# Routing of each batch moved into the attention loop, with silu computed from tanh

## The chip, the cores and the metric

One Trainium2 chip; the program uses 1 of its 8 cores. The metric is device time in microseconds of one execution, the median of several runs. Engines: PE (TensorE), DVE (VectorE), ACT (ScalarE), POOL (GpSimd) and SP (SyncE, here a DMA queue). Each executes its own list in order; semaphores join them.

## The reference

All in float32, for 16 batches of 256 tokens and 128 channels (4096 tokens):

```
mod = silu(c) @ wmod            -> sa, ca, ga, sb, cb, gb per batch
h = layernorm(x) * (1 + ca) + sa
scores = QK^T/sqrt(8) + Q . rel_table[clip(j - i)]     16 heads of 8
x = x + ga * (softmax(scores) @ V @ Wo + bo)
h = layernorm(x) * (1 + cb) + sb
logits = silu(h @ rw1 + rb1) @ rw2 + rb2               hidden 512, 8 experts
top 2 of 8, softmax of the two logits as weights
out = sum over the two of weight * (silu(h @ w1[e] + b1[e]) @ w2[e] + b2[e])
x = x + gb * out
```

The choice of experts is data: a token's row must be placed with those of the same expert before that expert's matmuls, and placed by rank, so that each expert's rows lie together.

## The kernel before

The program is four blocks one behind the other, with a join of all engines between them: `attention`, `route`, `experts`, `combine`.

**attention** runs over 16 batches `b`, and in each over 8 pairs of heads `p`: 128 steps, written out, so that every wait is for a constant. Each engine has its own `step(b, p)`. For a pair, PE multiplies Q by a table of relative distances (`distances`, line 512, into `psD`), DVE copies that to `stage` (`put_out`, 694), and SP writes it to DRAM and reads it back skewed as `bias` (264 to 276). This is done AHEAD = 5 pairs early. Then PE forms `scores` (524), DVE adds the bias and finds the negated maximum in one instruction per quarter (`maxima`, 741, line 749), ACT takes four exponentials with their sums (`exps`, 408, line 417), PE turns P (eight transposes of 128x128, `turn`, line 543), ACT copies the turned P out of PSUM (`gather`, 421, line 428), and every second step PE weighs V with two pairs (`weigh`, 547). The order on PE in a step is: distances of the pair 5 ahead; transposes of the pair before; scores of the pair after; weighing; one job.

A job is one of eight small tasks per batch, one for each step (`JOB_SLOTS`, line 44): projections `q01`, `q23`, `k01`, `k23` and `v` for the next batch, `nh` (turn of the normalised rows of two batches ahead), and `y`, `t` (output projection and its turn back) for the batch before. All use one PSUM bank, `psM`; the reader is DVE, but ACT for `nh` and `y` (line 434), one step later. Three waits matter later: `scores` waits for the four maxima of the pair before it (526), since `psS` is single; `turn` waits for the exponentials and for the earlier gather (539, 540); `put_out` waits for its distances (697).

POOL makes the stacked low and high parts of Q and K (`stack`, 325), normalises the next rows (`normalise`, 337), widens the inverse sums (361), and splits one piece of the experts' weights per batch (`split_piece`, 342), in that order.

**route** (860) starts when all of x is final. It goes over 8 chunks of 512 tokens: DVE normalises, PE turns, DVE modulates, PE multiplies by `rw1`, ACT takes `Silu` with its bias (982), PE multiplies by `rw2` (1056), the logits are turned back, DVE finds the two largest by eighteen small dependent instructions (`choose`, 1116), PE counts ranks by two matmuls (`rank`, 1019), DVE makes slots (1144), and POOL sends the rows to `slots_d`, one indirect store for 128 rows, eight per chunk (`dispatch`, 961). Then the counts give the fill stores (931 to 937, SP) and the job tables (1195 to 1214); the gate rows are spread by PE and ACT (1076 to 1086, 1002 to 1007).

**experts** (1217) loads per job 384 rows and the weights of its expert, 29 jobs; the first load of rows waits for all indirect stores (1279). **combine** (1435) weighs and adds.

Of the kernel before, what the change touches and what calls it, by code (L numbers as in the profile page):

```python
# [33 lines left out]
AHEAD = 5  # L34
SLOTS = 8
RW = 3 * REL
# [4 lines left out]
REST = slice(4, TT)  # L41

START_JOBS = 7
JOB_SLOTS = ("q01", "q23", "v", "y", "k01", "k23", "nh", "t")
JOBS_OF = {}


def list_jobs():

    count = START_JOBS  # L50
    for b in range(B + 1):
        for p, name in enumerate(JOB_SLOTS):
            of = b - 1 if name in ("y", "t") else b + 2 if name == "nh" else b + 1
            if 0 <= of < B:
                JOBS_OF[b, p] = name, count, of
                count += 1


list_jobs()


def job_no(name, b):

    return JOBS_OF[b, JOB_SLOTS.index(name)][1]


CT = 512
# [16 lines left out]
def program(nc, q, Wq, bq, Wk, bk, Wv, bv, Wo, bo, rel, rw1, rb1, rw2, rb2, w1, b1, w2, b2, c,  # L84
# [3 lines left out]
    with ExitStack() as ctx:  # L88
        def sb(name, shape, dt=FP):
# [14 lines left out]
        b2T = sb("b2T", [128, EXP])  # L104
        ahead = [(rw1_s[:], rw1),
# [7 lines left out]
                  ahead, (rw2_s, rb2T), w1, w2, pairs_d)  # L113
        mixture(nc, X, ident, modT, mv, rstd, rw1_s, rb1T, rw2_s, rb2T, pairs_d, b1T, b2T, out_v)
# [23 lines left out]
def attention(nc, x_v, X, ident, modT, mv, rstd, Wq, bq, Wk, bk, Wv, bv, Wo, bo, rel, c, wmod,  # L138
              ahead, padded, w1, w2, pairs_d):

    ctx = ExitStack()
    with ctx:
# [44 lines left out]
        stage = t("stage", [128, SLOTS, 2, 2, RW])  # L187
# [15 lines left out]

        def pt(name, shape):
            return ctx.enter_context(nc.psum_tensor(name, shape, FP))
# [5 lines left out]
        psM = pt("psM", [128, 512])  # L211

        def sm(name):
# [23 lines left out]
            sm("raw_in"), sm("one_done"), sm("pair_high"), sm("pair_done"), sm("pair_out"))  # L237
        written = [sm(f"written{s}") for s in range(SLOTS)]
# [6 lines left out]
        def _(sp):  # L245
# [18 lines left out]
            def write(b, n):  # L264
                sp.wait_ge(dist_out, PAIRS * b + n + 1)
                past(sp, bias_in[n], 32 * b)
                sp.dma_start(dist_rows[n, :, :, 0:RW],
                             stage[:, n, :, :, :].rearrange("p h q c -> p (h q) c")).then_inc(written[n], 16)
# [19 lines left out]
            for b in range(B):  # L288
# [9 lines left out]
                if b == 1:  # L298
# [9 lines left out]
        def _(pool):  # L308
# [16 lines left out]
            def stack(b, par, i, count):  # L325

                pool.wait_ge(job_done, count + 1)
# [24 lines left out]
            for tile in padded:  # L352
                pool.memset(tile[:], 0.0).then_inc(pads_zero, 1)
            pool.memset(one[:], 1.0).then_inc(one_done, 1)
            pool.wait_ge(one_done, 1)
            for i, count in enumerate((1, 2, 3, 4)):
                stack(0, 0, i, count)
            pool.wait_ge(job_full, 1)
            normalise(1)

# [6 lines left out]
            for b in range(B - 1):  # L367
                if b > 0:
                    widen(b - 1)
                for i in range(2):  # L370
                    stack(b + 1, (b + 1) % 2, i, job_no(JOB_SLOTS[i], b))
                if b < B - 2:
                    if b == 0:
                        pool.wait_ge(rstd_done, 2)
                    pool.wait_ge(job_full, job_no("nh", b - 1) + 1 if b else START_JOBS)
                    normalise(b + 2)
                split_piece(b)
                for i in range(2):
                    stack(b + 1, (b + 1) % 2, 2 + i, job_no(JOB_SLOTS[4 + i], b))
            widen(B - 2)  # L380
            split_piece(B - 1)
            widen(B - 1)

        @block.scalar
        def _(act):
# [45 lines left out]
            def take(name, count, b):  # L431
                act.wait_ge(job_full, count + 1)
                k, shift = (1, modT[:, 0, b:b + 1]) if name == "nh" else (2, gabo[:, b:b + 1])
                act.activation((hT if name == "nh" else yT)[:], psM[:, 0:S], ACT.Identity,  # L434
                               scale=modT[:, k, b:b + 1], bias=shift).then_inc(job_done, 1)

            def rows(b):
# [3 lines left out]

            def step(b, p):
                exps(b, p)
                if p == 2 and b > 0:
                    rows(b - 1)
                job = JOBS_OF.get(before(b, p))
                if job and job[0] in ("nh", "y"):
                    take(*job)
                if (b, p) > (0, 0):
                    gather(*before(b, p))  # L450

            for b in range(B):
# [4 lines left out]
            gather(B - 1, PAIRS - 1)  # L457
            act.wait_ge(var_done, 3)
            act.activation(rstd[:, EARLY], mv[:, EARLY, 1], ACT.Sqrt).then_inc(sqrt_done, 1)
            rows(B - 1)  # L460
            take(*JOBS_OF[B, 3])

        @block.tensor
        def _(pe):
# [23 lines left out]
            def job(name, count, b, par, bank):  # L488

                if name == "nh":  # L490
                    pe.wait_ge(nrm_done, b + 1)
                    for k in range(2):
                        mm = pe.transpose(bank[:, 128 * k:128 * k + 128], nrm[:, k, :], ident[:])
                elif name == "v":
                    for k in range(JB):
                        mm = pe.matmul(bank[:, 128 * k:128 * k + 128], hT[:, 128 * k:128 * k + 128],
                                       Wv_s[:], start=True, stop=True)
# [3 lines left out]
                elif name == "t":  # L501
                    for k in range(2):
                        mm = pe.transpose(bank[:, 128 * k:128 * k + 128], yT[:, 128 * k:128 * k + 128], ident[:])
# [6 lines left out]
                mm.then_inc(job_full, 1)  # L510

            def distances(b, par, p, bank):

# [1020 lines left out]
```

## Time and profile before

| | us |
|---|---|
| median of 3 runs | 789.5 (785.27 to 791.19) |
| the profiled execution's own time | 787.46 |
| its span, first to last instruction | 785.7 |
| mean granted TensorE clock | 0.921 |
| busy: PE, weight load | 660.8, 476.7 |
| busy: DVE, ACT, POOL | 571.0, 592.0, 378.3 |
| moved by DMA | 172.18 MB, mean 219 GB/s |

```profile
PE   4499999999999999999999868996329999999500
DVE  5996789898999899889998667764106665666327
ACT  2178899999999999999999955552109888888432
POOL 2543555455545645464545110777702556555614
PEclk9788999999999999999999989998559999999955
```

The span in 40 slices of 19.6 us; a digit is the busy share in tenths (PEclk: the granted clock). Slices 3 to 23 are the attention loop, 24 to 29 the routing and its end, 30 to 38 the experts, the last two the combine. Busy shares over the whole span average over these, so the views by stretch below are the ones to read.

### The profile page before, as it was taken

What the parts mean: (1) busy time and instruction counts of PE and PEld (TensorE: products, weight loads), DVE (VectorE), ACT (ScalarE), POOL (GpSimd) and SP (SyncE); (2) the same over time, 40 slices, a digit from 0 to 9 for tenths busy, and PEclk for the clock granted to TensorE, in tenths of its full rate; (3) what the DMA queues carried; (4) which work ended last, traced back from release to release, by engine and by line L of the source; (5) the groups of instructions that cost most, each with busy time, mean ns of one, the idle gap of its engine ahead of it and who ended that gap; (6) DMA issues with size and microseconds to landing.
All of it is one profiled execution on the core that took longest, in us unless ns stands there. A gap on an engine that the chain in (4) does not pass through costs nothing. (4 is left out here: it accounts for less than half of the span.)

```text
span 785.7 us, 16946 instructions
## 1 busy us (share of the span) xinstructions
PE 660.8 (84%) x4706; PEld 476.7 (61%) x4706; DVE 571.0 (73%) x2074; ACT 592.0 (75%) x1727; POOL 378.3 (48%) x388
## 2 busy tenths in 40 slices
PE   4499999999999999999999868996329999999500
PEld 3266666666666667666666534553318999999500
DVE  5996789898999899889998667764106665666327
ACT  2178899999999999999999955552109888888432
POOL 2543555455545645464545110777702556555614
PEclk9788999999999999999999989998559999999955
DMA  5859889889898889988989700111346888888256
GB/s 164 256 178 288 221 256 299 279 259 283 274 308 273 263 269 287 280 279 263 307 270 282 230 11 4 52 54 51 135 140 200 276 281 278 264 266 293 72 143 178
DMA packets 189426, 172.18 MB, mean 219 GB/s; under 512 B 18115, under 2 KB 175588, under 8 KB 189334
## 3 DMA queue, kind: packets, MB, share of 16 engines
q1 hardware_dynamic: 184070, 162.54, 67.5%
q0 software_dynamic: 4832, 8.44, 3.1%
q8 instruction: 38, 0.62, 0.3%
q14 instruction: 54, 0.44, 0.2%
q10 hardware_dynamic: 432, 0.14, 0.1%
HBM read 97.94 MB, written 74.63 MB: 220 GB/s over the span
## 5 line engine op out<-in xcount | busy, mean ns | idle before, releaser
L417 ACT ACTIVATE P<-NS,nmax 128x256 f32<-128x256 f32 x512 | 254.3, 506 | 14.6 <-DVE nmax L749 11.5
L749 DVE CUSTOM_DVE_ANT_0 NS<-psS,bias 128x256 f32<-128x256 f32 x512 | 186.1, 420 | 28.6 <-PE psS L532 20.8
L543 PE MATMUL psT<-ident,P 128*128 128x128 f32 x1024 | 143.2, 284 | 4.1 <-ACT PT L428 3.9
L428 ACT ACTIVATE PT<-psT 128x512 f32<-128x512 f32 x256 | 136.7, 587 | 6.4 <-PE psT L543 6.4
L1297 POOL DMA_INDIRECT results_d<-y,row_u x87 | 86.0, 989 | 91.7 <-ACT y L1316 73.4
L543 PEld LDWEIGHTS psT<-ident,P 128*128 128x128 f32 x1024 | 112.6, 144 | 18.5 <-ACT P L417 5.3
L699 DVE COPY stage<-psDist 128x768 f32<-128x768 f32 x126 | 118.9, 944 | 2.6 <-PE psDist L520 2.6
L417 ACT ACTIVATION_READ_ACCUMULATOR P<-NS,nmax 128x1 f32 x512 | 100.7, 197 | 0.0
L1414 DVE TENSOR_TENSOR FL<-F,FH 128x384 fp32r<-128x384 f32 x116 | 61.9, 555 | 50.7 <-ACT FH L1330 50.7
L1322 ACT ACTIVATE F<-psH,b1T 128x384 f32<-128x384 f32 x116 | 66.2, 583 | 21.5 <-PE psH L1373 21.0
L966 POOL DMA_INDIRECT slots_d<-rows,slot_u x64 | 61.6, 962 | 42.6 <-DVE slot_u L1152 23.4
L508 PE MATMUL psM<-hT,Wqk 128*128 128x256 f32 x248 | 72.9, 419 | 3.3 <-ACT yT L434 3.3
L332 POOL TENSOR_TENSOR part<-xqk,lowQ 128x512 fp32r<-128x512 f32 x32 | 33.3, 1040 | 83.8 <-DVE xqk L690 83.7
L532 PE MATMUL psS<-Kst,Qst 32*128 32x256 f32 x512 | 65.6, 334 | 8.5 <-DVE nmax L749 8.3
L555 PE MATMUL psO<-PT,V 128*32 128x256 f32 x1024 | 69.9, 391 | 0.7 <-ACT PT L428 0.7
L690 DVE TENSOR_SCALAR xqk<-psM,bqk 128x256 f32<-128x256 f32 x124 | 54.2, 479 | 19.1 <-PE psM L508 19.0
L332 POOL TENSOR_TENSOR part<-xqk,lowK 128x512 fp32r<-128x512 f32 x32 | 33.3, 1040 | 66.7 <-DVE xqk L690 66.4
L520 PE MATMUL psDist<-Tst,Qst 32*128 32x192 f32 x504 | 60.0, 316 | 2.0 <-DVE stage L699 2.0
L520 PEld LDWEIGHTS psDist<-Tst,Qst 32*128 32x128 f32 x504 | 38.2, 187 | 36.0 <-issue 30.7
L1330 ACT ACTIVATE FH<-F 128x384 fp32r<-128x384 f32 x116 | 58.1, 532 | 0.0
L532 PEld LDWEIGHTS psS<-Kst,Qst 32*128 32x128 f32 x512 | 38.9, 187 | 31.1 <-issue 18.3
L508 PEld LDWEIGHTS psM<-hT,Wqk 128*128 128x128 f32 x248 | 44.7, 200 | 19.5 <-issue 6.8
(222 smaller groups left out, 1186.0 us busy)
## 6 DMA issues: line engine op xcount, KB each, us to landing
dist_d<-stage SPq DMA_DIRECT2D x128, 384.0 KB, 4.2
bias<-dist_d SPq DMA_DIRECT2D x256, 192.0 KB, 3.3
wUp<-pairs_d SPq DMA_DIRECT2D x29, 512.0 KB, 4.5
wDown<-pairs_d SPq DMA_DIRECT2D x29, 512.0 KB, 5.0
pairs_d<-pair SPq DMA_DIRECT2D x16, 512.0 KB, 3.1
x<-slots_d SPq DMA_DIRECT2D x29, 193.5 KB
raw<-in_L_ffn_w_dram SPq DMA_DIRECT2D x16, 256.0 KB, 3.6
y<-results_d SPq DMA_DIRECT2D x16, 256.0 KB, 5.1
```

The lines of the kernel that those rows point to most:

```text
L332: then(pool.tensor_tensor(part[:], xqk[:, i, :, :], rep(low[:], 1, 2).broadcast_to([128, 2, S]), ALU.mult))
L417: act.activation(P[:, p % 2, h, q, :], NS[:, p % 2, h, q, :], ACT.Exp, scale=-1.0, bias=nmax[:, p % 2, k:k + 1], accum_out=lsum[:, b % 2, ...
L428: act.activation(PT[:, (p // 2) % 2, 2 * (p % 2) + h, :], psT[:, h, :], ACT.Copy)\
L508: mm = pe.matmul(bank[:, S * n:S * n + S], w[:, 128 * g:128 * g + 128], hT[:], start=True, stop=True)
L520: mm = pe.matmul(bank[:, h, S * q:S * q + RW], Qst[at, par, g, 128 * q:128 * q + 128], Tst[at, q, :], start=True, stop=True)
L532: mm = pe.matmul(psS[:, h, S * q:S * q + S], Qst[at, par, g, 128 * q:128 * q + 128], Kst[at, par, g, :], start=True, stop=True)
L543: mm = pe.transpose(psT[:, h, S * k + 128 * q:S * k + 128 * q + 128], P[:, p % 2, h, q, 128 * k:128 * k + 128], ident[:])
L555: mm = pe.matmul(psO[32 * a:32 * a + 32, 0:S], V[:, par, k, g, a, :, :].rearrange("p c d -> p (c d)"), PT[:, g % 2, a, S * k:S * k + S], s ...
L699: dve.tensor_copy(stage[:, p, :, :, :], bank[:].rearrange("p h (q c) -> p h q c", q=2)[:, :, :, 0:RW])\
L749: dve.tensor_tensor_reduce(NS[:, p % 2, h, q, :], psS[:, h, S * q:S * q + S], bias[:, p, h, q, :], 1.0, 3e38, ALU.add, ALU.min, nmax[:, p ...
L1297: pool.indirect_dma_start(out=results_d, out_offset=bass.IndirectOffsetOnAxis(ap=row_u[:, j, k:k + 1], axis=0), in_=y[:, j % 2, k, :], in_ ...
L1322: act.activation(F[:, k, :], psH[:, k % 2, 0:ET], ACT.Silu, bias=b1T[:, bass.ds(e, 1), k:k + 1].rearrange("p a k -> p (a k)"))\
```

## The change

The block `route` is gone; what is left of it, the counts, fills, job tables and gate rows, is the block `tables`. Everything else of the routing is done per batch in the attention's steps, which go on for LAST = 5 further rounds of 8 steps without attention work. For batch r: x is final and its moments are taken in round r+1; POOL renormalises, PE turns, and the two router jobs (`u01`, `u23`) run in round r+2; `logits` and its turn (`rows`) in r+3; the choice (DVE the maxima, POOL the keys, masks and counts) and `rank` in r+4; slots and the four indirect stores in r+5.

There are now two lists of jobs: `M_SLOTS` in `psM`, up to two jobs in a step, and `X_SLOTS` in `spare`, the columns 384 to 511 of `psD`'s two banks, which the distances leave free since they are packed side by side. `t` moved from the first list to the second. As the spare columns share banks with the distances, `put_out` waits for the step's spare job, and a spare job for the put_out before. The distances of a pair, now 6 ahead, are issued inside `scores`, two after each two score matmuls, on the other two quarters of the rows. PE's order in a step becomes: transposes of the pair before; scores of the pair after with distances of the pair 6 ahead; spare job; weighing; job in psM. `stage` has 4 buffers instead of 8. ACT gets, per batch, four Identity and four Tanh passes of 128x256 and a copy; POOL the product of z and th. silu(u) = 0.5 (z + z tanh(u/2)) with z = u + bias; the 0.5 is in rw2, and z and z*th go to the logits as two accumulated matmuls. The router weights are loaded in batch 0 instead of 1. POOL gets an inverse square root as a power with one Newton step in place of ACT's Sqrt.

```diff
-AHEAD = 5
+AHEAD = 6
 SLOTS = 8
+STAGES = 4
+RINGS = 4
+LAST = 5
+M_SLOTS = ((("q23", 1),), (("k01", 1),), (("k23", 1),), (("logits", -3), ("v", 1)),
+           (("y", -1), ("nh", 2)), (("u01", -2),), (("u23", -2),), (("q01", 2),))
+X_SLOTS = ((), (), (), (("turn", -2),), (("back", -2),), (("rows", -3),), (("t", -1),), (("rank", -4),))
+BY_ACT = ("y", "nh", "u01", "u23", "back")
```

POOL's order in a round b is now `keys(b-4, 0)`, stack 0, `widen(b-1)`, `mix(b-3, 1)`, stack 1, `knock_out(b-4)`, `normalise_again(b-2)`, stack 2, `normalise(b+2)`, `keys(b-4, 1)`, stack 3, `count(b-4)`, `send(b-5)`, `split_piece(b)`, `fill_rows(b-2)`, `mix(b-2, 0)`. `mix` is the product of z and th, half a batch in each; `send` the four indirect stores. The new longer ones:

```diff
+            def normalise_again(r):
...
+                then(pool.tensor_scalar(var2[:], mv2[:, :, 1], EPS, None, ALU.add))
+                then(pool.tensor_tensor(rstd2[:], var2[:], power[:], ALU.pow))
+                then(pool.tensor_tensor(tmp2[:], rstd2[:], rstd2[:], ALU.mult))
+                then(pool.tensor_tensor(tmp2[:], tmp2[:], var2[:], ALU.mult))
+                then(pool.tensor_scalar(tmp2[:], tmp2[:], -0.5, 1.5, ALU.mult, ALU.add))
+                then(pool.tensor_tensor(rstd2[:], rstd2[:], tmp2[:], ALU.mult))
+                then(pool.tensor_tensor(n2[:], X[:, at, :], mv2[:, :, 0:1].broadcast_to([128, 2, E]), ALU.subtract))
+                pool.tensor_tensor(n2[:], n2[:], rep(rstd2[:], 2, E), ALU.mult).then_inc(norm2_done, 1)
...
+            def mix(r, half):
+                pool.wait_ge(m_act, so_far(M_DONE, r + 2, 5 + half)[2])
+                at = slice(2 * half, 2 * half + 2)
+                pool.tensor_tensor(th[:, at, :], z[:, at, :], th[:, at, :], ALU.mult).then_inc(mix_done, 1)
```

ACT, the readers of `u01` and `u23`, and PE:

```diff
+                    for k in range(2):
+                        n = 2 * ("u01", "u23").index(name) + k
+                        at = slice(S * k, S * k + S)
+                        act.activation(z[:, n, :], psM[:, at], ACT.Identity, bias=rb1T[:, n:n + 1])
+                        i = act.activation(th[:, n, :], psM[:, at], ACT.Tanh, bias=rb1h[:, n:n + 1], scale=0.5)
...
+            def scores(b, p, of=None, at_step=None):
                 g, a0 = p // 2, 2 * (p % 2)
                 past(pe, max_done, 4 * (PAIRS * b + p))
                 if p % 4 == 0:
                     pe.wait_ge(stack_done, 4 * b + p // 4 + 3)
+                if of:
+                    b2, p2 = of
+                    pe.wait_ge(dist_out, PAIRS * b2 + p2)
+                    spare_taken(*at_step)
...
                 for q in range(2):
                     for h in range(2):
                         at = slice(32 * (a0 + h), 32 * (a0 + h) + 32)
...
+                    for h in range(2 if of else 0):
+                        at = slice(32 * (2 - a0 + h), 32 * (2 - a0 + h) + 32)
+                        mm = pe.matmul(psD[:, h, RW * q:RW * q + RW], Qst[at, b2 % 2, p2 // 2, 128 * q:128 * q + 128],
+                                       Tst[at, q, :], start=True, stop=True)
+                if of:
+                    mm.then_inc(dist_done, 1)
...
             def step(b, p):
-                later = shifted(b, p, AHEAD)
-                if later[0] < B:
-                    pe.wait_ge(dist_out, PAIRS * b + p + AHEAD)
-                    distances(later[0], later[0] % 2, later[1], psD)
...
+                if (0, 0) < (b, p) <= (B, 0):
                     turn(*before(b, p))
...
+                    scores(*after, later if later[0] < B else None, (b, p))
+                for name, of in X_OF.get((b, p), ()):
+                    past(pe, dist_out, min(PAIRS * b + p + AHEAD, STEPS))
+                    spare_taken(b, p)
+                    extra(name, of)
```

DVE, its step (`pick` is one of the four maxima of the choice; `take_extra` reads the spare columns):

```diff
             def step(b, p):
...
+                if b < B:
+                    maxima(b, p)
+                if routed and p in (0, 4):
+                    pick(route_r, 0 if p == 0 else 3)
+                if meant and p == 7:
+                    moments_again(mean_r)
+                if 0 <= b - 5 < B and p == 0:
+                    slots(b - 5, 0)
...
+                        take(name, of, psM, int(name == "v")).then_inc(m_dve, 1)
+                if p == 0 and 0 < b <= B:
                     inverses(b - 1)
...
+                n = PAIRS * b + p + AHEAD
+                if n < STEPS:
+                    past(dve, x_full, so_far(X_DONE, b, p)[0])
+                    put_out(n, psD)
+                if p == 2 and 0 < b <= B:
                     context(b - 1)
+                for name, of in X_OF.get((b, p), ()):
+                    if name not in BY_ACT:
+                        dve.wait_ge(x_full, X_DONE[b, p][0] + 1)
+                        take_extra(name, of)
+                if routed and p in (1, 2):
+                    pick(route_r, p)
```

## Rows read from the trace of the kernel before

**Rows 1.** View by windows: busy us of each engine, instructions, granted clock, DMA
```profile
144.00:336.00 192.00, 189.98 (x1652) 130.23 (x1651) 173.44 (x653) 186.75 (x623) 98.71 (x97) 1.00 0.91 280
...
457.90:583.80 125.90, 85.92 (x313) 47.03 (x313) 63.45 (x315) 45.07 (x69) 63.74 (x74) 0.82 0.19 65
583.80:754.70 170.90, 151.30 (x870) 139.55 (x870) 93.21 (x203) 130.00 (x290) 86.04 (x87) 0.95 0.70 225
```

**Rows 2.** View of line 757, the whole span
```profile
L757 DVE RECIPROCAL linv<-lsum x16: 341/344/350, 67.4 to 456.0; 128x32 f32<-128x32 f32 x16
```

**Rows 3.** PE in order of time: start, us, operation, out<-in, count
```profile
244.89 1.07 PE L555 MATMUL psO<-PT,V 128*32 128x256 f32 x16
245.89 1.13 PE L508 MATMUL psM<-hT,Wqk 128*128 128x256 f32 x4
246.95 0.47 PE L520 MATMUL psDist<-Tst,Qst 32*128 32x192 f32 x4
247.35 1.09 PE L543 MATMUL psT<-ident,P 128*128 128x128 f32 x8
248.37 0.50 PE L532 MATMUL psS<-Kst,Qst 32*128 32x256 f32 x4
248.80 0.44 PE L493 MATMUL psM<-ident,nrm 128*128 128x128 f32 x2
249.17 0.47 PE L520 MATMUL psDist<-Tst,Qst 32*128 32x192 f32 x4
```

**Rows 4.** DVE in order of time, 428 to 431 us
```profile
428.34 0.42 DVE L749 CUSTOM_DVE_ANT_0 NS<-psS,bias 128x256 f32<-128x256 f32 x1
...
429.72 0.95 DVE L699 COPY stage<-psDist 128x768 f32<-128x768 f32 x1
430.59 0.42 DVE L749 CUSTOM_DVE_ANT_0 NS<-psS,bias 128x256 f32<-128x256 f32 x1
```

**Rows 5.** PE and DVE in order of time, 265 to 267 us
```profile
265.37 0.47 PE L520 MATMUL psDist<-Tst,Qst 32*128 32x192 f32 x4
...
265.88 0.96 DVE L699 COPY stage<-psDist 128x768 f32<-128x768 f32 x1 [0.16 <-PE psDist L520]
```

**Rows 6.** Groups of lines, 144 to 336 us: busy, mean ns, idle before and its releasers
```profile
L417 ACT ACTIVATE P<-NS,nmax 128x256 f32<-128x256 f32 x241 | 119.7, 507 | 3.2 <-DVE nmax L749 3.1
...
L428 ACT ACTIVATE PT<-psT 128x512 f32<-128x512 f32 x120 | 64.0, 587 | 2.0 <-PE psT L543 2.0
L699 DVE COPY stage<-psDist 128x768 f32<-128x768 f32 x60 | 56.5, 942 | 1.2 <-PE psDist L520 1.2
...
L332 POOL TENSOR_TENSOR part<-xqk,lowQ 128x512 fp32r<-128x512 f32 x15 | 15.6, 1040 | 33.0 <-DVE xqk L690 33.0
...
L434 ACT ACTIVATE hT<-psM,modT 128x256 f32<-128x256 f32 x8 | 4.4, 544 | 0.0
```

**Rows 7.** PE in order of time, 26 to 27 us
```profile
26.16 0.36 PE L520 MATMUL psDist<-Tst,Qst 32*128 32x192 f32 x2
...
26.37 0.27 PE L520 MATMUL psS<-Tst,Qst 32*128 32x192 f32 x2
```

**Rows 8.** Groups of lines, 445 to 575 us
```profile
L966 POOL DMA_INDIRECT slots_d<-rows,slot_u x64 | 61.6, 962 | 42.6 <-DVE slot_u L1152 23.4 <-issue 19.2
...
L943 POOL MEMSET fill<- 128x3 f32 x1 | 0.2, 209 | 0.1
```

**Rows 9.** The seam in order of time, 550 to 584 us
```profile
550.77 9.12 SPq L936 DMA_DIRECT2D slots_d<-fill  x8
...
568.71 0.96 POOL L966 DMA_INDIRECT slots_d<-rows,slot_u  x1 [0.30 <-issue]
575.93 1.49 SPq L1273 DMA_DIRECT2D wUp<-pairs_d  x2
...
583.84 0.90 PE L1353 MATMUL psX<-ident,x 128*128 128x128 f32 x3 [26.74 <-DMA x<-slots_d]
```

**Rows 10.** ACT in order of time, 36 to 38 us
```profile
36.73 1.28 ACT L417 ACT_TABLE_LOAD   x1
```

More of the change, by code:

```diff
@@ L138, in attention @@
 def attention(nc, x_v, X, ident, modT, mv, rstd, Wq, bq, Wk, bk, Wv, bv, Wo, bo, rel, c, wmod,
-              ahead, padded, w1, w2, pairs_d):
+              ahead, rw1_s, rb1T, rw2_s, rb2T, w1, w2, pairs_d, rows, slot_u, v1, v2, earlier, ones,
+              slots_d, sent):
     ctx = ExitStack()
@@ L440, in rows, with back @@
                 act.activation(lrow[:], psO[:, S:2 * S], ACT.Copy).then_inc(lrow_done, 1)
+            def back(r):
+                past(act, sent[r % RINGS], 64 * (r // RINGS))
+                act.activation(rows[:, 0, r % RINGS, :, 0:E], spare, ACT.Copy).then_inc(x_act, 1)
             def step(b, p):
[L443 to L452, printed above, removed]
+                if b < B:
+                    exps(b, p)
+                if p == 2 and 0 < b <= B:
+                    sums(b - 1)
+                at = before(b, p)
+                for name, of in M_OF.get(at, ()):
+                    if name in BY_ACT:
+                        act.wait_ge(m_full, M_DONE[at][0] + 1)
+                        take(name, of)
+                if (0, 0) < (b, p) <= (B, 0):
+                    gather(*at)
+                for name, of in X_OF.get((b, p), ()):
+                    if name in BY_ACT:
+                        act.wait_ge(x_full, X_DONE[b, p][0] + 1)
+                        act.wait_ge(dist_out, min(PAIRS * b + p + AHEAD + 1, STEPS))
+                        back(of)
+            for b in range(B + LAST):
                 if b == 1:
@@ L456, in _ @@
                     step(b, p)
[L457 to L461, printed above, removed]
         @block.tensor
@@ L775, in step @@
             def step(b, p):
-                maxima(b, p)
-                job = JOBS_OF.get(before(b, p))
-                if job and job[0] not in ("nh", "y"):
-                    take(job[0], job[1], job[2], job[2] % 2, psM)
-                if p == 0 and b > 0:
-                    inverses(b - 1)
-                later = shifted(b, p, AHEAD)
-                if later[0] < B:
-                    put_out(*later, psD)
-                if p == 2 and b > 0:
-                    context(b - 1)
+                route_r, mean_r = b - 4, b - 1
@@ L857, in mixture, with tables @@
         combine(nc, X, results_d, p1, p2, gbB, y_sent, out_v)
-def route(nc, X, ident, modT, mv, rstd, rw1_s, rb1T, rw2_s, rb2T, slots_d,
-          p2, gbB, firstrow, expert, rows, slot_u, fill, sent, filled):
+def tables(nc, ident, modT, v1, v2, earlier, ones, slots_d, p2, gbB, firstrow, expert, fill, filled):
     with ExitStack() as ctx:
@@ L1062, in _ @@
-            turn(0, 0)
-            for c in range(3):
-                step(c, c % 2)
-            with pe.Fori(1, CHUNKS // 2 - 1) as m:
-                step(2 * m + 1, 1)
-                step(2 * m + 2, 0)
-            step(CHUNKS - 1, 1, last=True)
-            turn_logits(CHUNKS - 1)
-            rank(CHUNKS - 1, 1)
-            pe.wait_ge(slotted, CHUNKS)
-            pe.matmul(psR[:, 0:EXP], ones[:], earlier[:, 1, CK, :], start=True, stop=True)\
-                .then_inc(counted, 1)
+            pe.wait_ge(totalled, 1)
@@ L1076, in _ @@
+            pe.matmul(psR[:, 0:EXP], ones[:], total[:], start=True, stop=True).then_inc(counted, 1)
             pe.transpose(psL[0:B, 0:E], modT[:, 5, :], ident[:]).then_inc(gate2, 1)
```

687 lines of the change are left out of this document (351 added, 336 removed).

## The prediction

> **What bounds the kernel now.** I read the windows by stage first, then the groups of the attention loop, then one batch of it in order of time, then the seam between loop and experts. Three stretches matter [rows 1]. In the steady attention loop (144 to 336 us) PE is busy 189.98 of 192 us, ACT 186.75, DVE 173.44, POOL 98.71. Between the loop's last context gather (457.9) and the first matmul of an expert (583.8) lie 125.9 us, in which no compute engine passes 68%: this is what the change goes after. The experts (170.9 us) and the combine behind them keep their code; I take both unchanged.
>
> The loop's period is read from the reciprocal that stands once per batch: sixteen of them from 67.4 to 456.0 [rows 2], 25.9 us each; in the window of 192 us, 241 exponentials at 32 per batch are 7.53 batches, 25.5 us each [rows 1, 6]. PE alone explains it. From start to start of its groups [rows 3] it gives distances 0.40 us, eight transposes 1.02, scores 0.43, weighing 1.00, a Q or K projection 1.06, a pair of transposes 0.37. Per batch that is 8 x 1.85 + 4 x 1.00 + 4 x 1.06 + 2.3 for five small jobs like nh (v, y, nh, t, the spread of the sums) = 25.3. ACT's busy time is 24.8 per batch (186.75 / 7.53). So two engines are full, and DVE has a tenth to spare.
>
> **What leaves.** The routing stage, and with it most of the 125.9 us.
>
> **What stays behind the loop.** First the drain, iterations 16 to 20, which POOL runs in order and nothing else fills. An indirect store takes it 0.96 + 0.30 us [rows 8], four per batch 5.05. A product of 128x512 takes 1.04 (th by z, half a batch) [rows 6]; a small instruction 0.2 to 0.3 with its wait, as the 0.21 us memset [rows 8]. Renormalising is six small ones and two of 128x256, 2.6 us; the masks, keys and counts of a batch some twelve small ones, 2.5, and four trips to DVE's maxima, 1.5. Iterations 16 and 17 come to 15 each, 18 to 10.5, 19 to 9.5, 20 to 5: 55 us, begun 4 us before the last gather, as DVE's last maxima end that early. So 51 (40 to 60). Inside the loop the sends of a batch lie beside other engines' work; here nothing covers them.
> Then the end of the block: before, 6.3 us from POOL's last store to the next block's first transfer (569.67 to 575.93) [rows 9]. Then the tables: 2.6 us up to the counts, the eight fill stores by SP 9.1 us [rows 9], 0.6 to the next block: 12.3. Then 9, of which the trace shows 7.9 from the first weight load to the first expert matmul [rows 9], and 1 is register loads. Sum 51 + 6.3 + 12.3 + 9 = 79, against 125.9: **47 us gained**.
>
> **What the loop pays, engine by engine.**
> PE gets per batch two router jobs of 1.06 (the Q/K shape) = 2.1; logits, eight matmuls of 32 columns of weights, the weighing's shape, 1.0; three more pairs of transposes 1.1; the ranks, four short instructions, 0.5. Together 4.7. Scores and distances become one group D: 0.83 as they stand, less if the loads overlap. The only place where groups on different row quarters follow each other is the start, where the distances of pairs 0 and 1 finish together in 0.48 us [rows 7], as long as one group alone. I take D = 0.69: eight weight loads at 0.065 plus the pause of 0.17 before a group; bounds 0.45 and 0.83. PE: 25.3 + 4.7 - 8 x 0.14 = 28.9.
> The Trainium skill, page "TensorE: Matmul & The Clock Gate", section on packing small matmuls, says that matmuls in distinct row groups run concurrently; the start agrees (0.48 for two groups), and by it alone D would be about 0.45 and the result 794 us. I keep 0.69, since in the loop the four score matmuls in two row groups still take 0.43 [rows 3].
> ACT gets eight passes of 128x256 (z and tanh) at 0.45 to 0.54 [rows 6], 3.6 to 4.4, and the rows' copy, 0.4: 28.8 to 29.6. That Exp and Tanh need no table load between them is not in this trace; rival D prices it.
> DVE gets h2T and logitT (0.5 each), ten small ones of 0.2, two moments: 3.2; it was at 23.0, so 26.3. POOL: 13.1 + 13 = 26. SP issues no more than before; the four stores per batch (66 KB each) are small beside 6 MB of distances.
>
> **The new wait** decides, not these sums. Before, the distances of a step were issued ahead of the transposes and scores, so put_out never waited (the stage copies: 1.2 us idle in all [rows 6]). Now they sit inside `scores`, which waits for the four maxima of the same step; put_out stands on DVE between those maxima and the next. This closes a ring: maxima 1.38 [rows 4], 0.14 to PE, group D until DVE may read 0.77 (before 0.51 for one group [rows 5], plus four loads), stage copy 0.87 [rows 4]: 3.16 us per step, more than ACT's 3.0 (four exponentials at 0.49 from start to start, two gathers 1.06). In steps 3 to 7 the new job on the spare columns comes before put_out too: +0.43, and its reader (h2T 0.48, logits 0.2, X 0.38, ranks 0.25) before the next maxima.
> PE has its own sum per step (D + job + weighing + transposes), and neither carries slack over, as scores start when both are there. Two worked out: step 3 has on PE D 0.69, turn 0.37, weighing 1.00, logits and v 1.64, transposes 1.02 = 4.72, and on the ring 3.16 + 0.43 + 0.48 = 4.07; step 4 has on PE 0.69 + 0.37 + y and nh 1.00 + 1.02 = 3.08, and on the ring 3.16 + 0.43 = 3.59. The larger of the two, pairs 0 to 7:
> 0: ring 3.36 (the projection of Q and the reciprocal push the copy). 1: PE 4.04. 2: ring 3.74 (context, a maximum). 3: PE 4.72 (turn, weighing, logits and v). 4: ring 3.59. 5: PE 4.14. 6: ring 3.97. 7: PE 4.27. Together **31.8 us per batch** against 25.5.
> Loop: batch 0 30 us, batch 1 (no routing yet) 28, batches 2 and 3 30.5 and 31.5, eleven at 31.8, the last 29.5 = 499 us from the first maximum to the last gather, against 420.5 (37.4 to 457.9): +79; one more distance and projection ahead of it +1.5.
> **Sum:** 787.5 (the profiled execution) - 47 + 80.5 = 821. That execution is 2 us under the median of 789.5; I leave 821 as the median.
>
> **Rivals.**
> A. ACT alone sets the pace. If the ring is shorter than I make it and steps even each other out, the loop runs at ACT's floor, 28.7. Then the batches are 30, 27, 28, 28.5, eleven of 28.7, 28 = 457: +36.7 + 1.5 - 47 = **779 us**, faster. For it: all sums of engines lie at or under 29.6. Against: in the trace before PE does no evening out; each of its steps is as long as its own groups [rows 3]. It decides under 29.3 us per batch; there the gain is gone. Chance 0.2, those of its cases included in which the drain is also 10 us shorter.
> B. The ring at its short end, all of it overlapping as at the start [rows 7]: D 0.48, readable after 0.5. Each step is 0.25 less: 29.8 per batch, 27 us in all, **794**: no difference. Chance 0.17.
> C. More than I forecast, because router steps collide. In pairs 6 and 7 ACT does exps 2.0, four router passes 1.8, gather 1.06 = 4.9 us, while the transposes of that step wait for the gather's first half. Lag 0.9 + 0.6, and POOL's in-order list (26 of 31.8 us, with unpriced powers) may hold a maximum 1 us: 34.3 per batch, **854**. Chance 0.15.
> D. A table load at each turn between Exp and Tanh: four per batch at 1.28 us, the load before the first exponential [rows 10], +5 per batch or more: **890**. Chance 0.05. The Trainium skill, "ScalarE: Activation LUTs", section on table sets, puts both into one set; no row here shows it.
> That the routing is still serial behind the loop is excluded: only iterations 16 to 20 lie there.
>
> **Chances.** Forecast (800 to 840) 0.43, A 0.2, B 0.17, C 0.15, D 0.05. One percent of 789.5 is 8 us, about what a measurement tells from no change: under 781.6 is faster, over 797.4 slower. A is almost all faster; B mostly same; the rest slower: 0.2, 0.16, 0.64. Range 775 to 855: below lies two fifths of A (0.08), above half of C and all of D (0.12). The forecast's own range is 800 to 840.
>
> **What would show it.** Reciprocals about 31.8 us apart from batch 4 on; stage copies idle about 0.7 us each behind PE's distances; distances starting within the scores' group; PE busy under 92% and ACT about 90% in the loop, so no engine full. No table load after the first exponential. From last gather to first expert matmul about 79 us, with twenty of POOL's stores in it, four per 10 to 15 us. Reciprocals under 29.3 us apart make it wrong in sign; over 33 point to C, and then the transposes wait for the gathers in pairs 6 and 7. A drain under 40 us means POOL's small instructions were priced too high.

## The result, and the profile after

The changed kernel takes **959.3 us** (median of 10 runs, 955.6 to 965.4) against 788.4 (10 runs of the kernel before beside it, 785.3 to 792.8): the ratio is **1.216, interval 1.213 to 1.220**, 171 us slower. The forecast was 821 with a range of 775 to 855: the direction is right, four fifths of the loss were not foreseen.

The slices of the changed kernel (23.9 us each) answer to those of the time and profile section:

```profile
PE   4678877877658585766758585857533499999900
DVE  5878867865648474655747474653111166666518
ACT  2277888877658675856757675867111388888713
POOL 2545446748466484847557484836773045556534
PEclk9578999999798797969788797978555599999965
```

In the loop (slices 2 to 27) no engine reaches 9, and every second slice or so all of them dip together. That is a common wait, not a full engine. By windows (the columns of [rows 1]), steady loop and tail:

```profile
200.00:500.00 300.00, 206.35 (x1784) 144.10 (x1782) 181.11 (x710) 200.72 (x644) 188.56 (x308) 0.86 0.56 174
664.80:753.20 88.40, 32.28 (x152) 21.82 (x152) 12.83 (x60) 10.65 (x25) 47.39 (x107) 0.52 0.18 60
```

PE is busy for 69% where it was for 99%. The reciprocals, which answer to [rows 2]:

```profile
L999 DVE RECIPROCAL linv<-lsum x16: 341/344/344, 76.1 to 662.3; 128x32 f32<-128x32 f32 x16
```

Their mean distance is 39.1 us, in the steady part (294.8 to 551.6, six batches) 42.8. The difference of the spans, 957.0 - 785.7 = 171.3, splits at these marks: up to the first reciprocal +8.7; first to last +197.6; from there to the first expert matmul (90.9 instead of 127.8) -36.9; the rest +1.9.

What the engines wait for in 200 to 500 us (us in total, times, longest):

```profile
DVE stage L942 <- DMA dist_d<-stage: 77.3, 8, 10.5
POOL key L451 <- DVE v L1016: 75.3, 7, 11.8
PEld psS L748 <- DVE nmax L991: 69.6, 32, 8.8
ACT P L571 <- DVE nmax L991: 69.3, 21, 9.5
```

Four waits of nearly the same length: PE and ACT wait for DVE's maxima, POOL for DVE's pick, and DVE for a write of distances out of `stage`. So the question goes to SP, which issues that write. Its own waits, the changed kernel in the same window and then the kernel before (144 to 336):

```profile
SPq L340 <- POOL pair L399: 141.5, 7, 20.9
```

```profile
SPq L286 <- POOL pair L347: 22.4, 7, 3.8
```

One batch of the changed kernel in order of time, first SP's queue, then POOL, then DVE:

```profile
342.59 0.36 SPq L321 DMA_DIRECT2D dist_d<-stage  x1
343.22 1.04 SPq L330 DMA_DIRECT2D bias<-dist_d  x2
365.21 0.35 SPq L340 DMA_DIRECT2D pairs_d<-pair  x1
366.14 0.85 SPq L321 DMA_DIRECT2D dist_d<-stage  x1
```

```profile
356.89 0.20 POOL L472 TENSOR_TENSOR earlier<-earlier,both 128x8 f32<-128x8 f32 x1
357.62 1.12 POOL L487 DMA_INDIRECT slots_d<-rows,slot_u  x1 [0.52 <-issue]
...
361.57 0.96 POOL L487 DMA_INDIRECT slots_d<-rows,slot_u  x1 [0.31 <-issue]
362.56 1.27 POOL L397 TENSOR_TENSOR pair<-raw,one 128x512 fp32r<-128x512 f32 x1
363.91 1.27 POOL L399 TENSOR_TENSOR pair<-raw,pair 128x512 fp32r<-128x512 f32 x1
```

```profile
370.28 0.96 DVE L942 COPY stage<-psDist 128x768 f32<-128x768 f32 x1 [10.18 <-DMA dist_d<-stage]
```

SP's list for a round begins with `store_piece(b - 1)`, which waits for POOL's `split_piece(b - 1)`; the round's writes and reads of distances stand behind it. POOL now does `split_piece` at the end of its round, behind the choice and the four indirect stores. So SP issues nothing between 344.3 and 365.2 us. DVE fills the four buffers of `stage`, then stands 10.2 us until the write issued at 366.14 has read one. Neither the store nor the split has changed in cost. The waits close a circle, so the delay is not made up: POOL, whose round ends at 366.9 us, waits 11.1 us before its next `keys`, until DVE has come to the pick behind its own stall.

### The profile page after: what moved, and what is told of

Same layout as the page of the kernel before. It is cut to its first block and busy times, and to the rows that moved or that the text cites. A ratio compares the mean times of both kernels' runs of the same rounds, so it can differ in the third digit from the quotient of the medians.

```text
span 957.0 us, 18348 instructions
## 1 busy us (share of the span) xinstructions
PE 656.9 (69%) x4994; PEld 491.5 (51%) x4994; DVE 557.2 (58%) x1999; ACT 611.3 (64%) x1810; POOL 534.1 (56%) x821
## 5 line engine op out<-in xcount | busy, mean ns | idle before, releaser
L766 PE MATMUL psT<-ident,P 128*128 128x128 f32 x1024 | 147.9, 292 | 7.5 <-ACT PT L582 7.0
L748 PE MATMUL psS<-Kst,Qst 32*128 32x256 f32 x512 | 68.7, 348 | 120.5 <-DVE nmax L991 120.5
L766 PEld LDWEIGHTS psT<-ident,P 128*128 128x128 f32 x1024 | 129.2, 152 | 28.9 <-issue 13.4
L748 PEld LDWEIGHTS psS<-Kst,Qst 32*128 32x128 f32 x512 | 41.1, 198 | 148.9 <-DVE nmax L991 138.5
L571 ACT ACTIVATION_READ_ACCUMULATOR P<-NS,nmax 128x1 f32 x512 | 97.7, 191 | 0.0
L451 POOL TENSOR_SCALAR key<-logit,v 128x8 f32<-128x8 f32 x64 | 19.1, 310 | 133.3 <-DVE v L1016 133.3
L689 PE MATMUL psM<-hT,Wqk 128*128 128x256 f32 x244 | 81.8, 466 | 4.3 <-ACT th L598 2.3
L781 PE MATMUL psO<-PT,V 128*32 128x256 f32 x1024 | 81.6, 444 | 0.7 <-ACT PT L582 0.7
L1370 ACT ACTIVATE F<-psH,b1T 128x384 f32<-128x384 f32 x116 | 66.2, 584 | 19.5 <-PE psH L1421 18.9
L689 PEld LDWEIGHTS psM<-hT,Wqk 128*128 128x128 f32 x244 | 49.7, 226 | 25.6 <-issue 13.2
L677 PE MATMUL psM<-h2T,rw_s 128*128 128x256 f32 x128 | 41.2, 451 | 28.4 <-issue 28.4
```

The source lines that it names most:

```text
L571: act.activation(P[:, p % 2, h, q, :], NS[:, p % 2, h, q, :], ACT.Exp, scale=-1.0, bias=nmax[:, p % 2, k:k + 1], accum_out=lsum[:, b % 2, ...
L689: mm = pe.matmul(bank[:, S * n:S * n + S], w[:, 128 * g:128 * g + 128], hT[:], start=True, stop=True)
L748: mm = pe.matmul(psS[:, h, S * q:S * q + S], Qst[at, b % 2, g, 128 * q:128 * q + 128], Kst[at, b % 2, g, :], start=True, stop=True)
L766: mm = pe.transpose(psT[:, h, S * k + 128 * q:S * k + 128 * q + 128], P[:, p % 2, h, q, 128 * k:128 * k + 128], ident[:])
L781: mm = pe.matmul(psO[32 * a:32 * a + 32, 0:S], V[:, par, k, g, a, :, :].rearrange("p c d -> p (c d)"), PT[:, g % 2, a, S * k:S * k + S], s ...
L1370: act.activation(F[:, k, :], psH[:, k % 2, 0:ET], ACT.Silu, bias=b1T[:, bass.ds(e, 1), k:k + 1].rearrange("p a k -> p (a k)"))\
```

## Experiments

**Take SP's wait out of the way of the distances.** The store and the load are moved in SP's list behind a round's seventh write and the read behind it; POOL stays as it is.

```diff
             for b in range(B):
-                if b > 0:
-                    store_piece(b - 1)
-                load_piece(b)
+                if b == 0:
+                    load_piece(0)
                 for n in range(PAIRS):
                     write(b, n)
...
+                    if n == 6 and b > 0:
+                        store_piece(b - 1)
+                        load_piece(b)
```

> The changed kernel, with one thing moved: SP stores the split piece of the round before and loads the next one after the seventh pair of a round, not ahead of its first write. Theory S (SP stands behind POOL's split, which the change put last in POOL's round; meanwhile no distances are written, and the copy into 4 stage buffers waits): the 10 us wait of the stage copies once per batch goes, reciprocals 32 to 33 us apart instead of 42.8, total 835 to 855. Rival P (POOL's list is too full, and its keys, counts and sends set 42.8 us by themselves): 950 to 960. Rival T (the writes of distances themselves have become slow beside the indirect stores): 950 to 960, with the stage copies still waiting 10 us for a transfer.

Measured: **843.8 us** (842.4 to 848.0), 1.070 of the kernel before (1.064 to 1.076). A placement in one queue's list is worth 115 us of the 171. SP's waits for POOL's piece are gone from 200 to 400 us. What it has now, and the reciprocals of its early and late batches:

```profile
SPq L321 <- DVE stage L944: 93.6, 48, 4.5
SPq L330 <- DMA dist_d<-stage: 7.5, 7, 2.4
```

```profile
L1001 DVE RECIPROCAL linv<-lsum x5: 341/342/344, 75.1 to 198.6; 128x32 f32<-128x32 f32 x5
...
L1001 DVE RECIPROCAL linv<-lsum x4: 341/344/354, 462.4 to 550.0; 128x32 f32<-128x32 f32 x4
```

SP waits for data, as it should. Mean distance 31.7 us, from 198.6 to 462.4 (eight batches) 33.0, in the last three 29.2. The eight are not alike: four take 31.9 or 32.0 us at a granted TensorE clock of 1.00, the other four 33.4 to 34.6 us at 0.95 to 0.90. So about 1 us of the 33.0 goes with the clock. This kernel is called the **repaired kernel** below.

**Deeper staging instead.**

```diff
-STAGES = 4
+STAGES = 8
```

> The changed kernel with 8 stage buffers instead of 4, as before the change. If the depth of the stage alone were the cause, as good as the moved SP work: 835 to 855. Theory S: DVE's copies no longer wait, but SP still stands some 20 us a round and the skewed reads stand with it; the bias of the next batch's first pair then comes late and the maxima wait for it, 5 to 8 us per batch instead of 10: 890 to 935. Rival P: 950 to 960.

Measured: 959.4 us (958.4 to 959.6), nothing gained: the expectation was wrong. In 200 to 400 us:

```profile
DVE NS L991 <- issue: 43.0, 5, 9.9
```

The stall of 10 us has only moved from the copy to the maxima. The profile names no releaser for them; I read it as the wait for `bias`, since SP, which waits up to 21.2 us for the piece here too, issues its next reads at 370.8 to 372.4 us, such a read lands 3.3 us later (median), and the maximum starts at 375.9. More buffers do not help when SP issues no reads for 20 us, since the bias runs at most 6 pairs ahead. The halved `stage` is not the cause.

**Move POOL's split instead.** The changed kernel, with

```diff
                     normalise(b + 2)
+                if b < B:
+                    split_piece(b)
                 if 0 <= b - 4 < B:
                     keys(b - 4, 1)
...
                     send(b - 5)
-                if b < B:
-                    split_piece(b)
```

> The changed kernel with POOL's split of the weights put back ahead of the second keys, the fourth stack, the count and the four sends of its round; SP as in the changed kernel. Those come to 0.8 + 2.3 + 1.3 + 5.1 = 9.5 us. Theory S: SP is let go 9.5 us earlier, the wait of the stage copies falls from 10 us per batch to under 2, total 840 to 870. Rivals P and T: 950 to 960, as POOL has the same amount of work.

Measured: 874.1 us (872.1 to 875.5), ratio 1.106 (1.101 to 1.111), slightly above the expected range. Its waits in 200 to 400 us:

```profile
DVE kmax L1016 <- POOL key L454: 22.5, 6, 3.8
...
SPq L340 <- POOL pair L399: 63.8, 6, 10.7
```

Both sides are seen: SP still waits up to 10.7 us, which its slack covers as far as the stage copies go (none waits for a transfer any more), and the split's 2.6 us now stand in front of the keys, for which DVE waits up to 3.8 us. Moving the waiting instruction was better than hurrying what it waits for.

**The same fault alone, in the kernel before.** `split_piece(b)` behind the last two stacks:

```diff
-                split_piece(b)
                 for i in range(2):
                     stack(b + 1, (b + 1) % 2, 2 + i, job_no(JOB_SLOTS[4 + i], b))
+                split_piece(b)
```

> The kernel before, with POOL's split of the weights moved behind the last two stacks of its round; no routing moved, 8 stage buffers and 5 pairs ahead as they are. Theory S: the fourth stack ends about when pair 7 begins, the split 2.6 us later; only then does SP store the piece and write the distances of the next batch's first pair, whose bias needs 4.2 + 3.3 us more and comes 6 to 8 us late, once per batch: 31 to 33.5 us per batch, total 870 to 910. Rival (a POOL instruction that nobody computes with is off the path; a wait of SP is hidden by 8 buffers): 786 to 794.

Measured: **1023.1 us** (1016.8 to 1026.9), 1.291 (1.284 to 1.298). The kind of the expectation was right, its size far off (230 us lost against 80 to 120). In 200 to 400 us:

```profile
200.00:400.00 200.00, 148.95 (x1100) 99.53 (x1100) 116.38 (x427) 127.30 (x412) 66.61 (x65) 0.78 0.55 171
```
```profile
SPq L286 <- POOL pair L347: 78.0, 5, 15.6
```
```profile
DVE NS L749 <- issue: 44.8, 4, 11.9
```

The period is 40.8 us (reciprocals from 78.5 to 690.3). Per batch 11 us are the stall; some 4 more are left, in a stretch whose granted clock is 0.78 instead of 1.00. The clock is not separated from the rest.

**The fault and the repair together.** To see whether the queue is the whole of it, this kernel got SP's store and load moved as well; and the kernel before got that move alone.

> The kernel before, with POOL's split_piece behind the last two stacks of a round (which alone took it to 1023 us) and, with it, SP's store and load of the experts' piece moved from the head of a round to behind the read that follows its seventh write. Theory S (what cost the 235 us was SP standing in its list behind POOL's late piece, with the writes and reads of distances queued after it): SP then finds the piece done, the reciprocals fall back from 40 to about 26 us per batch, and the time is 785 to 805. Rival P (the late split itself disturbs POOL's stacks or the port shared with DVE, whatever SP does): the stacks stay late and at least 60 us of the loss stay, 850 or more.

> The kernel before with only SP's store and load moved behind the read after its seventh write of a round. There SP waits for POOL's piece 3.8 us per batch, with 5 pairs of slack ahead of the scores, and the stage copies wait 1.2 us in all, so by theory S there is nothing left to gain: 780 to 792, no difference. The rival, that the 3.8 us of SP cost the loop something, gives up to 20 us: 770 to 780.

Measured on one chip, the kernel before at 791.0: both edits **783.4** (779.2 to 784.8), ratio 0.990 (0.987 to 0.993); SP's move alone **781.6** (779.8 to 785.1), ratio 0.989 (0.985 to 0.993). The late split costs nothing that can be measured once SP doesn't stand in front of the distances (783.4 and 781.6 have overlapping ranges): all of the 231 us (1023.1 against 792.5 beside it) came through the queue, and rival P falls. And the kernel before had a little of the same fault, in a batch that the steady window doesn't show. DVE's reciprocals, the kernel before, then with SP's move alone:

```profile
67.40 0.35 DVE L757 RECIPROCAL linv<-lsum 128x32 f32<-128x32 f32 x1
99.16 0.34 DVE L757 RECIPROCAL linv<-lsum 128x32 f32<-128x32 f32 x1
```
```profile
67.34 0.35 DVE L759 RECIPROCAL linv<-lsum 128x32 f32<-128x32 f32 x1
93.46 0.34 DVE L759 RECIPROCAL linv<-lsum 128x32 f32<-128x32 f32 x1
```

5.6 us come from the second batch alone (31.8 against 26.1). There SP of the kernel before issues the router's loads and the piece, 80.4 to 86.8 us, ahead of the next write of distances, after 10.7 us of waits for POOL's piece in 37 to 140 us (none in the other kernel, where the router's loads stand ahead of a write as well, 78.3 to 84.2 us), and one maximum waits, by my reading for its bias:

```profile
97.44 0.42 DVE L749 CUSTOM_DVE_ANT_0 NS<-psS,bias 128x256 f32<-128x256 f32 x1 [2.54 <-issue]
```

That shows 2.5 of the 5.6; the granted clock over 67.4 to 144 us is 0.94 in the one and 1.00 in the other, and how the rest splits I can't tell. By the last reciprocal the lead is 7.3 us (448.7 against 456.0). The time lies in the expected range, but the argument for it, that nothing was left to gain, looked only at the steady part. This kernel is **1.1% faster (interval 0.7 to 1.5%)**; with the one that has both edits it is the fastest of the study, and has nothing of the change in it.

**What sets the repaired kernel's period?** First the ring: its distances issued by themselves ahead of the transposes.

```diff
+                later, after = shifted(b, p, AHEAD), shifted(b, p, 1)
+                if later[0] < B:
+                    past(pe, dist_out, PAIRS * b + p + AHEAD)
+                    spare_taken(b, p)
+                    distances(PAIRS * b + p + AHEAD, psD)
                 if (0, 0) < (b, p) <= (B, 0):
                     turn(*before(b, p))
-                later, after = shifted(b, p, AHEAD), shifted(b, p, 1)
                 if after[0] < B:
-                    scores(*after, later if later[0] < B else None, (b, p))
+                    scores(*after)
```

> The variant with SP's work later (843.8 us, 31.9 us per batch), with the distances issued by themselves ahead of the transposes, as before the change; the spare jobs stay behind the scores. Ring theory: put_out still waits for the spare job in pairs 3 to 7, so that only pairs 0 and 2 gain 0.1 to 0.4 us, while PE pays 0.4 us for a group of its own in each step that it bounds (1, 3, 5, 7): 31.5 to 33, total 838 to 860. Rival (distances inside scores are what costs the loop 6 us per batch): 27 to 29 us per batch, 760 to 800.

Then the spare jobs (the loop over `X_OF`) ahead of the transposes as well:

> As the last, and the spare jobs too are issued ahead of the transposes, so that put_out waits for nothing that stands behind the scores. Ring theory: no step is bound by the ring any more; PE's own work, 25.3 + 4.7 = 30.0 us per batch, and waits for POOL's rows in pair 3 and for ACT in pairs 6 and 7 remain: 30 to 31.5 us per batch, total 812 to 838. Rival (PE's wait for ACT's router passes and for POOL set the period, not the ring): 840 to 855.

And in the kernel before, its distances moved behind the scores:

```diff
-                if later[0] < B:
-                    pe.wait_ge(dist_out, PAIRS * b + p + AHEAD)
-                    distances(later[0], later[0] % 2, later[1], psD)
                 if (b, p) > (0, 0):
                     turn(*before(b, p))
...
                     scores(after[0], after[0] % 2, after[1])
+                if later[0] < B:
+                    pe.wait_ge(dist_out, PAIRS * b + p + AHEAD)
+                    distances(later[0], later[0] % 2, later[1], psD)
```

> The kernel before with one edit: PE issues the distances of a step behind the scores instead of ahead of the transposes; no routing is moved, and neither the number of buffers nor of pairs ahead changes. It measures the ring alone (maxima, scores and distances, stage copy, next maxima). Ring theory: a step is at least 1.38 + 0.14 + 0.94 + 0.87 = 3.33 us, with PE's own longer steps kept: 28.1 us per batch instead of 25.5, total 820 to 835. Rival (full engines set the pace, the order within a step does not): 786 to 792.

Measured, in this order: 847.6 us (846.6 to 849.1; ratio 1.071), as the ring theory expected; 854.5 (852.3 to 859.0; ratio 1.078), where the rival expected it; and 810.4 (808.1 to 810.8; ratio 1.025, 1.020 to 1.030), between the two. The stage copies, in 200 to 400 us of the repaired kernel (the one with distances first has 33.2 us idle in the place of 33.6, behind the same jobs), of the one with the spare jobs first too, and in 144 to 336 us of the last:

```profile
L944 DVE COPY stage<-psDist 128x768 f32<-128x768 f32 x50 | 47.6, 953 | 33.6 <-PE psDist L715 10.5 <-PE psDist L706 9.2 <-PE psDist L699 6.5
```
```profile
L948 DVE COPY stage<-psDist 128x768 f32<-128x768 f32 x48 | 45.4, 945 | 21.2 <-PE psDist L706 8.1 <-PE psDist L699 6.9 <-PE psDist L715 5.4
```
```profile
L699 DVE COPY stage<-psDist 128x768 f32<-128x768 f32 x57 | 54.6, 958 | 25.9 <-PE psDist L520 25.8
```

The ring is real where PE is full: 0.45 us per copy instead of 0.02 [rows 6], 27.1 us per batch instead of 25.9. In the repaired kernel the copies idle 0.67 us each, as forecast, but behind the spare jobs (lines 699 to 715), not behind the distances, so freeing the distances gains nothing: its steady batches take 32.6 us at a granted clock of 1.00, where the repaired kernel's at that clock take 31.9. With the spare jobs freed too, the idle time goes to other places: PE waits 11.1 us for POOL's normalised rows and ACT 23.2 us for the transposes. That part of the ring theory fell. This kernel's granted clock is 0.93 in 200 to 400 us, so its time shows the order of the jobs and the clock together.

**ACT's router passes.** The repaired kernel without the four z passes per batch (the router then computes something else).

```diff
-                        act.activation(z[:, n, :], psM[:, at], ACT.Identity, bias=rb1T[:, n:n + 1])
```

(POOL then squares the tanh, and the logits take it twice.)

> The changed kernel with SP's store and load moved (843.8 us, 31.9 us per batch), and without the four Identity passes that give z: only the tanh is taken, squared by POOL and used twice in the logits, so that the router computes something else. ACT has 2.0 us less per batch (four passes of about 0.5), all of it in pairs 6 and 7; PE, DVE and POOL have the same work. If the period of 31.9 is what the prediction made it, ring and PE step by step, pairs 6 and 7 do not hang on these passes: 31.4 to 31.9 per batch, 835 to 843. Rival A' (ACT's router passes in pairs 6 and 7 hold back the exponentials and thereby the transposes): half to all of the 2.0 us is gained, 29.9 to 30.9 per batch, 810 to 827.

> The changed kernel with SP's store and load moved and without the z passes (818 us; the router computes something else), and with the distances issued by themselves ahead of the transposes, as in the kernel before. With the z passes this order did not help (847.6 against 843.8). If ACT's passes had been hiding the ring, it shows now: group D at 0.43 instead of 0.4 + 0.43 costs PE 3 us per batch more, but the copies to stage no longer wait for it, and the period falls by 0.5 to 1.5 us, 795 to 810 us. Rival: the ring is no limit in either kernel, PE only gets longer: 816 to 830.

Measured: **818.4 us** (814.3 to 820.1), ratio 1.034 (1.030 to 1.038), 30.2 us per batch on average; and 830.5 (829.8 to 835.7; ratio 1.052) with the distances first. So the rival A' is right: of 2.0 us less on ACT, 1.5 per batch come off on average, 25 us in all. In the steady part it is 33.0 to 30.9, 2.1 us: 1.0 between batches at a granted clock of 1.00 in both kernels (31.9 to 30.9), the rest goes with the clock, as no batch there falls below 1.00 any more. The second edit again gains nothing and costs 12 us, as its rival said; that this is PE's longer list is argued, not shown (the steady batches grow by 1.0 us, the list by 3). Pairs 6 and 7 of the repaired kernel show how ACT's passes hold PE, first PE and then ACT:

```profile
356.04 1.10 PE L679 MATMUL psM<-h2T,rw_s 128*128 128x256 f32 x4 [1.59 <-issue]
```
```profile
355.46 0.48 ACT L600 ACTIVATE th<-psM,rb1h 128x256 f32<-128x256 f32 x1
```

The second router job needs the single bank `psM`, which ACT empties in four passes behind four exponentials. The label "issue" hides that: PE starts 0.1 us after the last tanh has ended. The transposes queue behind it.

**The drain on DVE.** The repaired kernel; for the last four batches DVE does the whole choice instead of passing keys and masks to POOL and back.

```diff
+HERE = B - 4
...
-                if 0 <= b - 4 < B:
+                if 0 <= b - 4 < HERE:
                     keys(b - 4, 0)
...
+                if routed and route_r >= HERE and p == 2:
+                    choose_here(route_r)
```

> The variant with SP's work later (843.8 us), in which DVE does the whole choice of the last four batches, whose choice falls behind the loop; POOL keeps renormalising, products, copies and stores. If the drain is POOL's list in order, POOL has 2.9 us and four trips to DVE less in each of four rounds, 15 to 20 us in all: 824 to 830. Rival (the drain is the chain of the last batch through the lists' fixed rounds, whoever works): 840 to 846.

Measured: 834.8 us (830.6 to 836.3), ratio 1.053 (1.048 to 1.058): 9 us less, about half, between the two expectations. POOL has less to do, but then waits for ACT's tanh passes (11.6 us in five waits between 552 and 605 us), so I take neither the list nor the chain to set the drain alone.

## Why the prediction was wrong, point by point

**The step that failed** is the sentence "SP issues no more than before; the four stores per batch (66 KB each) are small beside 6 MB of distances." It counts what is issued and not what each entry waits behind: SP's wait for POOL's piece was put at nothing. The order of POOL's round was listed in full ahead of the prediction, with `split_piece` behind `send`, but who waits for it was not asked, though the trace of the kernel before shows that wait (22.4 us in seven times, the longest 3.8). In its place the runs showed SP standing up to 20.9 us a round in front of the writes and reads of distances, and DVE 10.2 us behind it. Undoing it alone takes away 115 us of the 171, and no rival held it: C had a maximum held by POOL, for 1 us.

The rest is read on the repaired kernel, 843.8 us, against the forecast of 821 (own range 800 to 840). That this comes near is in part luck, as the points show.

- **Loop +80.5.** Measured +95.9 (last gather 553.8 against 457.9). The steady period was 33.0 against 31.8, of which about 1 us goes with the clock, a term that the prediction did not have. The first reciprocal came 7.7 us later where 1.5 was allowed. In a batch at a granted clock of 1.00 (scores from 330.43 to 362.36) the steps from pair 0 on took 3.03, 3.54, 3.43, 5.08, 4.07, 3.99, 4.37, 4.42, together 31.9. The longest step is step 3, as predicted. But steps 0, 1, 2 and 5 are 0.15 to 0.50 us shorter than forecast and the other four 0.15 to 0.48 longer: the sum is right by errors that cancel, and the next points show whose.
- **D = 0.69 was wrong; it is 0.43.** Eight matmuls on four quarters of the rows, start to start, in the changed kernel:

```profile
337.87 0.39 PE L748 MATMUL psS<-Kst,Qst 32*128 32x256 f32 x2
337.88 0.47 PE L754 MATMUL psDist<-Tst,Qst 32*128 32x192 f32 x4
338.09 0.28 PE L748 MATMUL psS<-Kst,Qst 32*128 32x256 f32 x2
338.30 1.13 PE L689 MATMUL psM<-hT,Wqk 128*128 128x256 f32 x4
```

  Four score matmuls alone took 0.43 before [rows 3]: the distances ride along at no cost. The Trainium skill's rule ("TensorE: Matmul & The Clock Gate", Part 3, packing small matmuls), which I set aside, is borne out by these rows. PE's sum is then 25.3 + 4.7 - 8 x 0.40 = 26.8 per batch, further from a bound than I had it.
- **The new wait.** Right that `put_out` stands in a cycle, wrong which member counts: the spare job (my +0.43), not D.
- **ACT** was taken as a sum (28.8 to 29.6; busy 28.4 in that batch) and not as a place. Rival C named the place, pairs 6 and 7, though there it is the second router job that waits for ACT to empty `psM`, with the transposes queued behind it; the z passes alone cost 1.5 us per batch.
- **Tail 79.** Measured 88.4 in the changed kernel: drain 62.3 (664.8 to the last store's end at 727.1) against 51; block end 5.6 against 6.3; tables 12.4 against 12.3; to the first expert matmul 8.0 against 9. The drain's iterations 17 to 20 took 18.9, 12.6, 10.9 and 5.0 where I had 15, 10.5, 9.5 and 5. The stores were priced right and the small instructions too low: a key or a mask is two instructions, 0.60 us together, where I had one of 0.2 to 0.3, and the power 0.72:

```profile
685.20 0.72 POOL L434 TENSOR_TENSOR rstd<-var,power 128x2 f32<-128x2 f32 x1
...
691.94 1.12 POOL L487 DMA_INDIRECT slots_d<-rows,slot_u  x1 [0.52 <-issue]
```

  In the repaired kernel the same stretch is 84.5 us, so the routing's move gives back 41 of the 47 us forecast.
- **Rival D** falls: the changed kernel's last table load before the experts is the one at 38.27 us, ahead of the first exponential. The Trainium skill ("ScalarE: Activation LUTs", on table sets) has Exp and Tanh in one set, and the trace agrees.

Open: the repaired loop without the z passes still takes 30.9 us per steady batch, all at a granted clock of 1.00, 4.1 over PE's sum. PE waits there for DVE's maxima (8.1 us in 200 to 400 us), the reader of V (6.7) and POOL's rows (6.1); how the 4.1 split is not shown. Open too is why the clock falls in some batches of the repaired kernel and not in others.

## What to carry to other kernels

When a step is moved to another place in an engine's list, look for who waits for its result, and in whose list that waiter stands in front of what: here a 0.35 us store that nothing in the loop needed held up the distances for 20 us. On an in-order queue put an entry that waits for slow data, not needed yet, behind the urgent ones; here that was better than making the data earlier (843.8 against 874.1 us), and worth 1% even in the tuned kernel. If several engines show waits of the same total, follow them until one waits for a DMA, and then read the issuing queue's own waits.

## What was unexpected of the hardware

- The granted clock fell with the stalls: 1.00 in the loop before, 0.86 in the changed kernel, 0.78 in the kernel before with the late split, 0.97 in the repaired one. In the kernel with the spare jobs first, PE waits 1.86 us, and the granted clock of the stretch behind it (343.9 to 347.0 us) is 0.50, the lower of its two levels (1.2 GHz, not 2.4). The eight transposes there take 1.92 us, where they took 1.09 at 339.07, and the weighing behind them 1.93 where it takes 1.07 at the full clock. PE in order of time:

```profile
343.92 0.66 PE L699 MATMUL psDist<-ident,n 128*128 128x128 f32 x2 [1.86 <-POOL n L442]
344.37 1.92 PE L768 MATMUL psT<-ident,P 128*128 128x128 f32 x8
```
- POOL's product of 128x512 takes 1.27 us when both inputs are full, and 1.04 in the stack's first instruction, one of whose inputs is a broadcast column [rows 6]; I had used the lower one for z times th. (z by th: 1.27 us on average over 14 in the changed kernel.)
